# Transposed attention probabilities leave PSUM in parts of 1024 and 256 columns instead of 512 and 768

## The chip, the cores and the metric

The kernel runs on one core of one Trainium2 chip. The metric is device microseconds for one execution. Three executions of the kernel before took 451.67, 453.0 and 453.1 us; their median is 453.0 us.

## The reference

One transformer block on two images of 512 rows and width 256: a modulated layer norm, causal attention with 32 query heads and 8 key/value heads of 64, a second modulated layer norm, and a feed-forward part with eight low-rank experts, two of them chosen for each row. The part that matters here is the attention:

```python
logits = jnp.einsum('bhqd,bhkd->bhqk', q, k) * scale
logits = jnp.where(causal, logits, jnp.finfo(dtype).min)
attn = jax.nn.softmax(logits, axis=-1)
out = jnp.einsum('bhqk,bhkd->bhqd', attn, v)
```

There are 2 x 32 = 64 heads to go through, each with 512 queries and up to 512 keys. Arithmetic is kept close to float32 by splitting each operand into a float16 high part and a float16 low part, and multiplying high by high, high by low and low by high.

## The kernel before, in words

Every engine has its instruction order written out by hand, and semaphores are the only thing that ties the engines together. The attention is a software pipeline over **periods** n = -3 to 63. One head has 1280 probabilities per partition, since the causal triangle in tiles of 128 has 4 + 3 + 2 + 1 = 10 tiles: query tile 3 has 512 columns, tile 2 has 384, tile 0 has 128 and tile 1 has 256. `ROW_OFF` lays them out as [tile 3 | tile 2, tile 0 | tile 1] at columns 0, 512, 896 and 1024, that is, over three PSUM banks of 512 columns each (`PT_BANK` is bank 2, so banks 2, 3 and 4).

In period n each engine does this, in this order:

- **PE** (TensorE): `transpose_probs(n+1)`, ten transposes of 128 x 128 into banks 2 to 4 (L574); `values(n)`, thirty small products (L598 to L602); `scores(n+2, 2)`; a step of a projection (L489 to L491); `scores(n+3, 0)`; from n = 10 on in even periods `output(n)`, twelve products of the output projection (L489 to L491 on `oT`), which wait for `normed` where they share the bank of `values` (all even periods to 50, and 56); further projection steps; `scores(n+3, 1)` (all scores are L555 and L557).
- **ACT** (ScalarE): `probs_high(n+1, 0)` and `probs_high(n+1, 1)`, which copy the two parts of the transposed probabilities out of PSUM as float16 (L1036, tile `ph`); `exps(n+2)`, four exponentials for the tiles 3, 2, 0, 1 (L1029); then whatever other copies are due: `raw` (L1023), `on_h` (L1043), `w_h` (L993), `rot` (L1008).
- **DVE** (VectorE): `row_max(n+2, 0)`; in odd periods an addition of the output projection; `row_max(n+2, 1)`; `probs_low(n+1, 0)`, which computes the float16 remainder of part 0 from PSUM and `ph` (L1392, tile `pl`); `norm(n)`, a reciprocal and a multiplication that read the products of `values(n)` and signal `normed` (L1401, L1405); `row_max(n+2, 2)` (L1384, 256 columns); `probs_low(n+1, 1)`.
- **POOL** (GpSimd) forms other low parts and the rotary embedding; **SP** issues DMAs.

The three pieces of `scores` and of `row_max` for a head are 0: tile 3, 1: tiles 2 and 0, 2: tile 1. They use two banks in turn, so a piece of scores waits until the reduction two pieces earlier has read its bank: `scores(n+3, 1)` waits for `row_max(n+2, 2)`.

Around the change these semaphores matter. `pt_done` tells ACT that the transposes of a part are there. `ph_ready` tells DVE that ACT has copied a part. `pl_ready` tells PE that DVE has read a part, so its banks may be written again, and that `values` may start. Below, t is the time since a period's first transpose.

Of the kernel before, what the change touches and what calls it, by code (L numbers as in the profile page):

```python
# [33 lines left out]
PROBS = 1280  # L34
FILLS = ([3], [2, 0], [1])

PARTS = (slice(0, 512), slice(512, PROBS))

# [79 lines left out]
def wait(eng, sem, value):  # L120

    if value < 1:
        return
    eng.wait_ge(sem, value)
# [8 lines left out]
def block_kernel(nc, x, chunks, cos, sin, cT, wmod, gateT, out, spill, gate_rows):  # L133
    ctx = ExitStack()
    with ctx:
# [312 lines left out]
        def _(pe):  # L448
# [113 lines left out]
            def transpose_probs(m):  # L562

                wait(pe, pl_ready, 2 * m - 1)
                if m == 0:
                    pe.wait_ge(raw_out, 2)
                    pe.wait_ge(vl_ready, 2)
                for i, qt in enumerate((3, 2, 0, 1)):
                    if i == 1:
                        wait(pe, pl_ready, 2 * m)  # L570
                    pe.wait_ge(exp_done, 4 * m + i + 1)
                    for kt in range(qt + 1):
                        c = ROW_OFF[qt] + kt * P
                        mm = pe.transpose(ps[:, PT_BANK + c // 512, c % 512:c % 512 + P], prob[:, m % 2, c:c + P], ident[:, :])  # L574
                    if i in (0, 3):
                        mm.then_inc(pt_done, 1)

            def values(m):
# [91 lines left out]
            for n in range(FIRST_PERIOD, HEADS):  # L670
# [3 lines left out]
                if 0 <= n + 1 < HEADS:  # L674
                    transpose_probs(n + 1)
# [275 lines left out]
        def _(act):  # L951
# [80 lines left out]
            def probs_high(m, part):  # L1032
                act.wait_ge(pt_done, 2 * m + part + 1)
                wait(act, pv_done, m - 1)
                c = PARTS[part]
                act.activation(ph[:, m % 2, c], ps[:, PT_BANK:PT_BANK + 3, :].rearrange("p a b -> p (a b)")[:, c],  # L1036
# [220 lines left out]
        def _(dve):  # L1257
# [131 lines left out]
            def probs_low(m, part):  # L1389
                dve.wait_ge(ph_ready, 2 * m + part + 1)  # L1390
                c = PARTS[part]
                dve.scalar_tensor_tensor(out=pl[:, m % 2, c],  # L1392
# [567 lines left out]
```

## Time and profile before

| what | value |
|---|---|
| three executions | 451.67, 453.0, 453.1 us (median 453.0) |
| span of the profiled execution | 447.9 us |
| what lies around the span (453.0 - 447.9; no own time of the profiled execution is shown) | 5.1 us |
| PE busy | 427.4 us, 95% of the span |
| DVE busy | 359.7 us, 80% |
| ACT busy | 349.4 us, 78% |
| POOL busy | 342.2 us, 76% |

Times are microseconds from the start of the span. An engine works through its instructions in order. An instruction's row in the timeline has its start, its duration, its engine, line, operation and tiles; equal neighbours are merged with a count (x10), and brackets give idle time of the engine just before it and what ended it. Back-to-back rows may overlap by about 0.1 us, as the next one starts while the last results are written. Groups list the mean duration in ns of all instructions of one form. "PEld" is PE's loading of weights, which overlaps its products.

### The profile page before, as it was taken

The numbers are of one execution on the slowest core, as the hardware profiler recorded it, in microseconds if no ns is written. First come the engines' busy times: TensorE is split into PE (matmuls) and PEld (weight loads), VectorE is DVE, ScalarE is ACT, GpSimd is POOL, SyncE is SP. The second block draws the span as 40 slices with busy tenths as digits, with TensorE's granted clock in tenths as the row PEclk, the third lists the DMA queues.
The fourth block names the chain that finished last, engine by engine and source line by source line (L and its number), as shares of the span: only waits on it lengthen the run. The fifth ranks groups of instructions, "written<-read, shape, count | busy, mean of one in ns | idle before, by whom it ended". The sixth has DMA issues, their size and how long they took to land.

```text
span 447.9 us, 12339 instructions
## 1 busy us (share of the span) xinstructions
PE 427.4 (95%) x4513; PEld 308.2 (69%) x4513; DVE 359.7 (80%) x995; ACT 349.4 (78%) x643; POOL 342.2 (76%) x305
## 2 busy tenths in 40 slices
PE   8989999899999999999999999998999989999994
PEld 4557777687877888778788787886866444554563
DVE  5978798688898889888888998998866778545567
ACT  4688999889899899989989979989846456743441
POOL 5677999997699986769999896874324894486692
PEclk9999999999999999999999999999999999999999
DMA  8466426658132694334349332257110000000001
GB/s 288 153 204 200 135 60 187 141 149 211 26 119 65 186 224 140 100 71 133 95 130 212 98 95 61 84 158 129 25 25 0 1 1 2 0 1 0 25 23 49
DMA packets 57020, 44.86 MB, mean 100 GB/s; under 512 B 35768, under 2 KB 48512, under 8 KB 56960
## 3 DMA queue, kind: packets, MB, share of 16 engines
q1 hardware_dynamic: 56352, 43.41, 35.9%
q8 instruction: 37, 0.61, 0.5%
q10 hardware_dynamic: 608, 0.66, 0.4%
q14 instruction: 23, 0.19, 0.1%
HBM read 23.93 MB, written 11.54 MB: 79 GB/s over the span
## 4 chain that ended last, share of the span: by engine, by line
PE 66%; POOL 12%; DVE 7%; issue 5%; ACT 4%; DMA 3%; SPq 2%; DVEq 0%; ACTq 0%; POOLq 0%
PE ps L574 11%; PE ps L489 10%; PE ps L491 9%; PE ps L490 9%; PE ps L555 5%; PE ps L557 5%; PE ps L820 3%; PE ps L598 3%; PE ps L602 3%; PE ps L600 3%; POOL raw L1686 2%; POOL rot L1686 2%; PE ps L850 2%; POOL rot L1705 2%; POOL on_l L1710 1%
## 5 line engine op out<-in xcount | busy, mean ns | idle before, releaser
L1392 DVE SCALAR_TENSOR_TENSOR pl<-ps,ph 128x512 f16<-128x512 f32 (+1 forms) x128 | 105.1, 821 | 21.9 <-ACT ph L1036 18.5
L1029 ACT ACTIVATE prob<-prob,least 128x512 f32<-128x512 f32 (+3 forms) x256 | 122.5, 554 | 0.0
L1384 DVE CUSTOM_DVE_ANT_0 prob<-ps,causal 128x512 f32<-128x512 f32 (+3 forms) x256 | 117.4, 484 | 5.1 <-PE ps L557 3.9
L1036 ACT ACTIVATE ph<-ps 128x512 f16<-128x512 f32 (+1 forms) x128 | 86.8, 700 | 20.2 <-PE ps L574 17.9
L574 PE MATMUL ps<-ident,prob 128*128 128x128 f32 x640 | 81.8, 274 | 0.7 <-DVE pl L1392 0.6
L555 PE MATMUL ps<-kT_h,qT 128*128 128x512 f16 (+3 forms) x256 | 76.2, 300 | 3.6 <-DVE least L1384 2.7
L574 PEld LDWEIGHTS ps<-ident,prob 128*128 128x128 f32 x640 | 68.9, 141 | 1.9 <-DVE pl L1392 1.3
L557 PE MATMUL ps<-kT_l,qT 128*128 128x512 f16 (+3 forms) x256 | 69.7, 299 | 0.0
L598 PE MATMUL ps<-vh,ph 128*128 128x65 f16 x640 | 64.9, 195 | 0.4 <-DVE pl L1392 0.4
L600 PE MATMUL ps<-vl,ph 128*128 128x64 f16 x640 | 64.9, 193 | 0.0
L602 PE MATMUL ps<-vh,pl 128*128 128x65 f16 x640 | 64.8, 193 | 0.0
L598 PEld LDWEIGHTS ps<-vh,ph 128*128 128x128 f16 x640 | 59.1, 97 | 0.7 <-DVE pl L1392 0.7
L600 PEld LDWEIGHTS ps<-vl,ph 128*128 128x128 f16 x640 | 58.7, 99 | 0.7
L602 PEld LDWEIGHTS ps<-vh,pl 128*128 128x128 f16 x640 | 58.8, 98 | 0.0
L1710 POOL TENSOR_TENSOR on_l<-on,on_h 128x512 f16<-128x512 f32 x31 | 36.1, 1164 | 26.1 <-ACT on_h L1043 26.1
L489 PE MATMUL ps<-hT_h,w_h 128*128 128x512 f16 x128 | 48.5, 379 | 0.3 <-DVE tm L1518 0.2
L491 PE MATMUL ps<-hT_h,w_l 128*128 128x512 f16 x128 | 48.5, 379 | 0.0
L490 PE MATMUL ps<-hT_l,w_h 128*128 128x512 f16 x128 | 48.5, 379 | 0.0
L1675 POOL TENSOR_TENSOR w_l<-wst,w_h 128x512 f16<-128x512 f32 x30 | 35.0, 1169 | 13.4 <-ACT w_h L993 11.0
L1705 POOL TENSOR_TENSOR rot<-rot 128x1024 f16<-128x1024 f32 x18 | 38.5, 2141 | 4.1 <-ACT rot L1008 4.1
L1686 POOL TENSOR_TENSOR raw<-raw,sin_sb 128x1024 f32<-128x1024 f32 x17 | 40.4, 2375 | 0.0
L1762 POOL TENSOR_TENSOR av_l<-av,av_h 128x512 f16<-128x512 f32 x20 | 27.7, 1388 | 16.6 <-ACT av_h L1169 16.5
(224 smaller groups left out, 998.7 us busy)
## 6 DMA issues: line engine op xcount, KB each, us to landing
spill<-rot SPq DMA_DIRECT2D x20, 512.0 KB, 3.2
wst<-chunks SPq DMA_DIRECT2D x30, 256.0 KB, 4.2
qT<-spill SPq DMA_DIRECT2D x15, 512.0 KB, 3.6
kT_h<-spill SPq DMA_DIRECT2D x6, 256.0 KB, 3.8
xs<-x SPq DMA_DIRECT2D x2, 512.0 KB, 5.7
oT<-wmod SPq DMA_DIRECT2D x2, 512.0 KB, 8.8
raw<-chunks SPq DMA_DIRECT2D x4, 256.0 KB, 4.8
out<-xs SPq DMA_DIRECT2D x4, 256.0 KB, 2.1
```

Of the source, the lines that this page charges most:

```text
L489: pe.matmul(o, lh, rh, start=first, stop=False)
L490: pe.matmul(o, lh, rl, start=False, stop=False)
L491: return pe.matmul(o, ll, rh, start=False, stop=last)
L555: pe.matmul(ps[:, bank, off:off + w], qT[:, q_slot(u, j), c], kT_h[:, sg % 2, kv, 0:w], start=True, stop=False)
L557: mm = pe.matmul(ps[:, bank, off:off + w], qT[:, q_slot(u, j), c], kT_l[:, sg % 2, kv, 0:w], start=False, stop=True)
L574: mm = pe.transpose(ps[:, PT_BANK + c // 512, c % 512:c % 512 + P], prob[:, m % 2, c:c + P], ident[:, :])
L598: pe.matmul(ps[:, PV_BANK, at:at + HD + 1], ph[:, m % 2, c:c + P], vh[:, sg % 2, kt, kv, :], start=first, stop=False)
L600: pe.matmul(ps[:, PV_BANK, at:at + HD], ph[:, m % 2, c:c + P], vl[:, sg % 2, kt, kv, :], start=False, stop=False)
L602: mm = pe.matmul(ps[:, PV_BANK, at:at + HD + 1], pl[:, m % 2, c:c + P], vh[:, sg % 2, kt, kv, :], start=False, stop=last)
L1029: act.activation(prob[:, m % 2, c], prob[:, m % 2, c], ACT.Exp, bias=least[:, m % 2, qt:qt + 1], scale=-1.0).then_inc(exp_done, 1)
L1384: ins = dve.tensor_tensor_reduce(prob[:, m % 2, at:at + w], ps[:, bank, off:off + w], causal[:, S - w:S], -1.0 / HD ** 0.5, 3.0e38, ALU.ad ...
L1392: dve.scalar_tensor_tensor(out=pl[:, m % 2, c], in0=ps[:, PT_BANK:PT_BANK + 3, :].rearrange("p a b -> p (a b)")[:, c], scalar=PROB_SCALE, ...
```

## The change

The boundary between the two parts of the probabilities in PSUM moves from column 512 to column 1024. Part 0 is now tiles 3, 2 and 0 (banks 2 and 3), part 1 is tile 1 alone (bank 4). `probs_high` and `probs_low` follow through `PARTS`. In `transpose_probs` the signal that part 0 is there moves from behind tile 3 (after four transposes) to behind tile 0 (after eight), and the wait for the release of part 1's bank moves from ahead of tile 2 to ahead of tile 1. No instruction is added or taken away, and no DMA.

```diff
-PARTS = (slice(0, 512), slice(512, PROBS))
+PARTS = (slice(0, 1024), slice(1024, PROBS))
...
                 for i, qt in enumerate((3, 2, 0, 1)):
-                    if i == 1:
+                    if i == 3:
                         wait(pe, pl_ready, 2 * m)
                     pe.wait_ge(exp_done, 4 * m + i + 1)
                     for kt in range(qt + 1):
                         c = ROW_OFF[qt] + kt * P
                         mm = pe.transpose(ps[:, PT_BANK + c // 512, c % 512:c % 512 + P], prob[:, m % 2, c:c + P], ident[:, :])
-                    if i in (0, 3):
+                    if i in (2, 3):
                         mm.then_inc(pt_done, 1)
```

On PE, in `transpose_probs` of every head, the ten transposes stand in the same order and the waits among them move:

```order
 L574 MATMUL ps<-ident,prob 128x128 [waits exp_done,pl_ready]
 L574 MATMUL ps<-ident,prob 128x128 x3
-L574 MATMUL ps<-ident,prob 128x128 [waits exp_done,pl_ready]
-L574 MATMUL ps<-ident,prob 128x128 x2
-L574 MATMUL ps<-ident,prob 128x128 [waits exp_done] x2
+L574 MATMUL ps<-ident,prob 128x128 [waits exp_done]
+L574 MATMUL ps<-ident,prob 128x128 x2
+L574 MATMUL ps<-ident,prob 128x128 [waits exp_done]
+L574 MATMUL ps<-ident,prob 128x128 [waits exp_done,pl_ready]
 L574 MATMUL ps<-ident,prob 128x128
```

The second wait for `pl_ready` has moved from the fifth transpose to the ninth.

On ACT, an even period in the middle of the attention, first before:

```order
L1036 ACTIVATE ph<-ps 128x512 [waits pv_done,pt_done]
L1036 ACTIVATE ph<-ps 128x768 [waits pv_done,pt_done]
L1029 ACTIVATE prob<-prob,least 128x512 [waits maxed]
L1029 ACTIVATE prob<-prob,least 128x384 [waits maxed]
L1029 ACTIVATE prob<-prob,least 128x128 [waits maxed]
L1029 ACTIVATE prob<-prob,least 128x256 [waits maxed]
L993 ACTIVATE w_h<-wst 128x512 [waits ld_chunk1]
```

and now:

```order
L1036 ACTIVATE ph<-ps 128x1024 [waits pv_done,pt_done]
L1036 ACTIVATE ph<-ps 128x256 [waits pv_done,pt_done]
L1029 ACTIVATE prob<-prob,least 128x512 [waits maxed]
L1029 ACTIVATE prob<-prob,least 128x384 [waits maxed]
L1029 ACTIVATE prob<-prob,least 128x128 [waits maxed]
L1029 ACTIVATE prob<-prob,least 128x256 [waits maxed]
L993 ACTIVATE w_h<-wst 128x512 [waits ld_chunk1]
```

Only the widths of the first two have changed; the exponentials and the other copies stand where they stood.

On DVE, the piece of a period from `probs_low` of part 0 to `probs_low` of part 1, before:

```order
L1392 SCALAR_TENSOR_TENSOR pl<-ps,ph 128x512 [waits ph_ready]
L1401 RECIPROCAL rsum<-ps 128x4 [waits pv_done]
L1405 TENSOR_TENSOR on<-ps,rsum 128x4x64 [waits onl_ready,rsum_ready]
L1384 ISA prob,least<-ps,causal 128x256 [waits s_done]
L1384 ISA least 128x1
L1392 SCALAR_TENSOR_TENSOR pl<-ps,ph 128x768 [waits ph_ready]
```

and now:

```order
L1392 SCALAR_TENSOR_TENSOR pl<-ps,ph 128x1024 [waits ph_ready]
L1401 RECIPROCAL rsum<-ps 128x4 [waits pv_done]
L1405 TENSOR_TENSOR on<-ps,rsum 128x4x64 [waits onl_ready,rsum_ready]
L1384 ISA prob,least<-ps,causal 128x256 [waits s_done]
L1384 ISA least 128x1
L1392 SCALAR_TENSOR_TENSOR pl<-ps,ph 128x256 [waits ph_ready]
```

The long instruction now stands ahead of `norm` and of the reduction of 256 columns, the short one behind them.

## Rows read from the trace of the kernel before

**Rows 1.** The page's chain that ended last, shares of the span by engine.

```profile
PE 66%; POOL 12%; DVE 7%; issue 5%; ACT 4%; DMA 3%; SPq 2%; DVEq 0%; ACTq 0%; POOLq 0%
```

**Rows 2.** Groups by form: count, busy us, mean ns of one, idle before.

```profile
L1392 DVE SCALAR_TENSOR_TENSOR pl<-ps,ph 128x768 f16<-128x768 f32 x64 | 60.9, 951 | 0.0
...
L1036 ACT ACTIVATE ph<-ps 128x768 f16<-128x768 f32 x64 | 51.8, 809 | 2.9 <-PE ps L574 1.1
...
L1392 DVE SCALAR_TENSOR_TENSOR pl<-ps,ph 128x512 f16<-128x512 f32 x64 | 44.2, 691 | 21.9 <-ACT ph L1036 18.5
...
L1036 ACT ACTIVATE ph<-ps 128x512 f16<-128x512 f32 x64 | 37.9, 592 | 17.3 <-PE ps L574 16.8
...
L1029 ACT ACTIVATE prob<-prob,least 128x256 f32<-128x256 f32 x64 | 32.0, 500 | 0.0
...
L1008 ACT ACTIVATE rot<-rot 128x1024 f16<-128x1024 f32 x18 | 18.9, 1049 | 2.5 <-POOL rot L1700 2.4
...
L1341 DVE TENSOR_TENSOR rot<-ps,cos_sb 128x1024 f32<-128x1024 f32 x3 | 3.7, 1220 | 0.0
```

**Rows 3.** Timeline of PE: periods 35 and 36, later the start of periods 49, 50.

```profile
201.55 1.26 PE L574 MATMUL ps<-ident,prob 128*128 128x128 f32 x10
...
205.94 1.26 PE L574 MATMUL ps<-ident,prob 128*128 128x128 f32 x10
...
209.24 0.27 PE L489 MATMUL ps<-w_h,oT 128*128 128x256 f16 x1
...
210.99 0.61 PE L574 MATMUL ps<-ident,prob 128*128 128x128 f32 x4
...
267.93 1.26 PE L574 MATMUL ps<-ident,prob 128*128 128x128 f32 x10
...
271.67 0.50 PE L574 MATMUL ps<-ident,prob 128*128 128x128 f32 x3
```

**Rows 4.** Timeline of ACT, period 35.

```profile
202.19 1.47 ACT L1036 ACTIVATE ph<-ps 128x512 f16<-128x512 f32 x2 [0.23 <-PE ps L574]
203.55 1.91 ACT L1029 ACTIVATE prob<-prob,least 128x512 f32<-128x512 f32 x4
```

**Rows 5.** Timeline of DVE, period 35.

```profile
202.82 0.69 DVE L1392 SCALAR_TENSOR_TENSOR pl<-ps,ph 128x512 f16<-128x512 f32 x1
203.76 0.18 DVE L1401 RECIPROCAL rsum<-ps 128x4 f32<-128x4 f32 x1 [0.24 <-PE ps L602]
203.98 0.42 DVE L1405 TENSOR_TENSOR on<-ps,rsum 128x256 f32<-128x256 f32 x1
204.32 0.42 DVE L1384 CUSTOM_DVE_ANT_0 prob<-ps,causal 128x256 f32<-128x256 f32 x1
204.66 0.08 DVE L1384 DVE_READ_ACCUMULATOR2_ANT least<- 128x1 f32 x1
```

**Rows 6.** Timeline of DVE and PE at the end of period 2.

```profile
48.02 0.41 DVE L1384 CUSTOM_DVE_ANT_0 prob<-ps,causal 128x256 f32<-128x256 f32 x1
...
48.50 0.34 PE L555 MATMUL ps<-kT_h,qT 128*128 128x384 f16 x1 [0.68 <-DVE least L1384]
...
48.95 1.18 PE L574 MATMUL ps<-ident,prob 128*128 128x128 f32 x9
```

**Rows 7.** Timeline of DVE and PE in period 14.

```profile
104.72 0.42 DVE L1405 TENSOR_TENSOR on<-ps,rsum 128x256 f32<-128x256 f32 x1
...
106.96 0.50 PE L574 MATMUL ps<-ident,prob 128*128 128x128 f32 x3
```

**Rows 8.** Timelines of the head: ACT around period 1's end, PE at periods 1, 11.

```profile
39.97 1.26 PE L574 MATMUL ps<-ident,prob 128*128 128x128 f32 x10
...
43.78 0.58 ACT L1023 ACTIVATE raw<-ps 128x512 f32<-128x512 f32 x1
...
46.25 1.28 ACT L1036 ACTIVATE ph<-ps 128x512 f16<-128x512 f32 x2
...
87.88 1.26 PE L574 MATMUL ps<-ident,prob 128*128 128x128 f32 x10
```

## Prediction

> **What bounds the kernel now.** I read the chain that ended last first: two thirds of it are PE, and DVE and ACT together have 11% [rows 1]. So PE sets the time, and a change on ACT or DVE counts where it makes PE wait. Then the timelines of two neighbouring periods in the middle, 35 and 36, engine by engine. PE goes from its first transpose at 201.55 to that of the next period at 205.94, which is 4.39 us, and from there to 210.99, which is 5.05 us with the output projection, which starts at t = 3.30 [rows 3]. Written as t from the first transpose, the other engines stand so in period 35. ACT's first `ph` starts at 0.64, when four transposes are done; the second follows at 1.30 (the pair ends at 2.11 and the second takes 0.81); the four exponentials go from 2.00 to 3.91 [rows 2, 4]. DVE's first `pl` starts at 1.27, 0.04 us after its `ph` ended; `norm` starts at 2.21 and idles 0.24 us before that for PE's last value product, it ends at 2.85; the reduction of 256 columns starts at 2.77 and the second `pl` at 3.11 [rows 5]. PE needs two of these in the same period: in even ones `normed` (2.85) for the output projection at 3.30, and in all the 256-column reduction for `scores(n+3, 1)`, which PE issues 0.45 us (48.95 - 48.50 [rows 6]) before the next first transpose, at 3.94. So there are margins of some 0.4 and 0.7 us.
>
> What happens when a margin is used up also stands in the trace, in periods where ACT came late. Period 2: the reduction starts at 48.02, PE idles 0.68 us for it, and the next first transpose comes at 48.95, 0.93 us behind the start of the reduction [rows 6]. I call this **the odd rule**. Period 14: `norm` ends at 105.14 and the next first transpose comes at 106.96, 1.82 us later (a short wait, twelve products, the scores) [rows 7]. This is **the even rule**.
>
> **The change, part by part.** *Durations.* No row has the new widths of these instructions. ACT's copies take 592 and 809 ns for 512 and 768 columns, so 217 ns per 256 columns; the line gives 1.03 us for 1024 and 0.38 for 256. The copy of 1024 columns `rot` takes 1.05, which is the upper end for it. DVE's take 691 and 951 ns; the line gives 1.21 and 0.43, and a DVE instruction of 1024 columns out of PSUM takes 1.22 [all rows 2]. For the short ones the ends are nothing and the 512-column rows (0.59 and 0.69). I take the line; between its ends the long pair moves by 0.03 us. Neither engine gets more or less work.
>
> *Part 0 is later.* ACT's first `ph` now waits for eight transposes, ten of which are issued in 1.1 us: 0.44 later, t = 1.08. It ends at 2.11, `pl` starts at 2.14. Back-to-back DVE rows overlap by 0.08 us (203.98 + 0.42 against 204.32), so `norm`, queued behind `pl` on DVE, starts at 3.27 instead of 2.21, ends at 3.91 (+0.64 as in rows 5), and the 256-column reduction starts at 3.83 (+0.56) instead of 2.77. Both are 1.06 us later, more than both margins.
>
> *Odd periods* then last 3.83 + 0.93 = 4.76 us instead of 4.39: **+0.37**. *Even periods with the output projection* last 3.91 + 1.82 = 5.73 instead of 5.05: **+0.68**; the odd rule would give 4.76 there and is hidden. From period 11 to 48 there are 19 of each: 7.0 + 12.9 = 19.9 us.
>
> *ACT behind it.* The exponentials start at 1.08 + 1.03 + 0.38 - 2 x 0.11 (the overlap of ACT's rows, 203.66 against 203.55 [rows 4]) = 2.27. Three are done by 3.7, the fourth waits for the reduction (3.83 + 0.42, about 4.28), takes 0.50, and other copies start at 4.67 instead of 3.8. In an odd period there are 4.76 + 1.08 - 4.67 = 1.17 us for them before the next `ph` is late, in an even one 2.1. In the head four such copies (`raw`, `on_h`, `w_h`, `rot`) take 46.25 - 43.78 = 2.47 us [rows 8], of which `rot` has 0.94 and the others half a microsecond each. Two fit into an odd period, `rot` as a third doesn't: 1.95 - 1.17 = 0.78 late, in four odd periods (17, 25, 33, 41), and the next even period is longer by that. With 0.36 after periods 11 and 13, less 0.5 that even periods wait today, **+3.3**.
>
> *The head*, periods 1 to 10, takes 87.88 - 39.97 = 47.9 us now [rows 8]; POOL carries the chain there. Five odd periods at 4.76 make 23.8. By their counts in the program (four, three, three, four and five copies, `rot` among the first and the last) and these durations ACT has 2.47, 1.53, 1.53, 2.06 and 3.0 us of other copies in them, so the `ph` of the five even ones are 1.30, 0.36, 0.36, 0.89 and 1.84 late. By the odd rule 2 and 4 last 6.06 and 5.12, 6 and 8 with four more transposes (0.44) 5.56 and 6.09, and 10 by the even rule 7.57: 30.4. Together 54.2, **+6.3**, and +1.3 ahead of period 1 by the odd rule. POOL's own work isn't longer and gets slack. If POOL hid all of it, the head would cost 1.3.
>
> *The tail*, from period 49: projections have run out, so odd periods last about 3.75 (271.67 - 267.93 = 3.74 [rows 3]) and go to 4.76; six of them, **+5.9** (the last are a little longer today). The even ones to 60 go up by 0 to 1.0 each, together 3.8, and the last head ends 0.9 later: **+4.7**.
>
> *Costed at nothing:* the second wait for `pl_ready`, now at the ninth transpose. The short `pl` ends at 4.17 + 0.43 = 4.60, the ninth transpose comes at 4.76 + 0.88; without that cover it would cost the difference. No queue of DMAs is passed by anything. The feed-forward part is unchanged.
>
> **Sum:** 19.9 + 3.3 + 7.6 + 10.6 = 41.4 us. It is made against a span of 447.9 us; what lies around the span (5.1) stays, so the median of 453.0 goes to **494.4 us**, 9% slower.
>
> The Trainium skill (Perfetto Trace Analysis, Optimizing Scalar/DVE Operations) says that grouping into larger operations helps an engine that is saturated, and that breaking instructions up lets work end sooner where an engine isn't saturated but leaves bubbles on others. By its second half the sum above holds, by its first there would be a small gain. DVE's 21.9 us of idle time ahead of the 512-column `pl` [rows 2] speak for the second.
>
> **The rivals.** *Only the bare waits* (15%): POOL hides the head but for 1.3, ACT's late copies find room, the tail gives 8. 19.9 + 1.3 + 8 = 29, so 482 us. For it: POOL has 12% of the chain. Against: the copies were counted one by one.
>
> *ACT's lateness runs on* (12%): it isn't worked off in even periods, as these lose the margin to waits for a projection or for POOL. Then a further 0.4 us in some 40 periods, 16 us: 510. For it: ACT has little room. Against: even periods have 2.1 us, and at most 1.5 is due.
>
> *Faster* (1%): today ACT starts its second `ph` 0.66 us behind the first, waiting for PE, though 0.48 (0.59 - 0.11) would do. After the change both run back to back, and ACT is through 0.18 us sooner relative to its start, 11 us in 64 heads: 442. It decides only if ACT, and not DVE's order, sets the period, that is if the last exponential does not wait. Against it: that exponential needs the reduction behind `norm`, at 4.28, when ACT is ready at 3.7.
>
> *Hidden after all* (2%): `norm` and the reduction aren't needed so soon, PE runs on into other work: 453. Against it: in periods 2 and 14 PE did wait.
>
> *The change doesn't do what it says:* the order of instructions shows the new widths and waits in every head, so no chance is given to it.
>
> **How the numbers follow.** Forecast 70%, the rest as above. The range from 480 to 508 us holds the forecast with its errors (0.1 us in each of 63 periods is 6 us), the bare waits and half of the running lateness. The measurement can tell about 0.3% (1.4 us) from no change: faster 0.01, within it 0.02, slower 0.97.
>
> **What would show it.** In the changed profile `ph` of 1024 columns takes about 1.03 us and starts at t = 1.08 where ACT is free; `pl` of 1024 takes 1.21 and starts at 2.14; `norm` ends at 3.91; period lengths of 4.76 and 5.73 alternate in the middle. The waits of PE for `least` (L1384) and for `on` (L1405) grow to some 15 us each (19 x 0.37 with head and tail, 19 x 0.68 with the same), and DVE enters the chain. It would be wrong if periods stay at 4.39 and 5.05, or if PE waits for something else, `pl` or `prob` above all.

## The result and the profile after

The changed kernel takes **494.31 us** (median of four executions, 492.38 to 495.13), the kernel before beside it 453.05 (four, 451.67 to 453.17). The ratio is **1.093**, 95% interval 1.0892 to 1.0969: slower by 9%, and 0.1 us from the forecast of 494.4. That it came so close is luck: two terms of the forecast were off by nearly the same amount with opposite signs, which the third section takes apart.

The profiled execution took 495.13 us with a span of 493.3. The page's busy times, the granted clock by slices and the chain that ended last:

```profile
PE 437.6 (89%) x4513; PEld 308.5 (63%) x4513; DVE 357.1 (72%) x995; ACT 352.0 (71%) x643; POOL 342.3 (69%) x305
...
PEclk9997999999999999999999999999999999999999
...
PE 17%; DVE 4%; issue 2%; ACT 1%; DVEq 0%; ACTq 0%
```

DVE, ACT and POOL have the work that they had before, within 3 us; PE shows 10 us more, in part because its clock was lower in two stretches, to which I come below, and in part because a product's row stands at its full length where the next product has to wait and no longer overlaps it: in periods 35 and 36 PE is busy 4.57 and 5.22 us instead of 4.39 and 5.05, with the same products. The rest of the 45 us is waits. The chain here covers only a quarter of the span (its shares add to 24%), so it says nothing of the attention and can't be laid beside [rows 1].

The groups by form (count, busy us, mean ns of one, idle before):

```profile
L1392 DVE SCALAR_TENSOR_TENSOR pl<-ps,ph 128x1024 f16<-128x1024 f32 x64 | 78.4, 1225 | 72.0 <-ACT ph L1036 71.9
...
L1036 ACT ACTIVATE ph<-ps 128x1024 f16<-128x1024 f32 x64 | 65.3, 1020 | 37.1 <-PE ps L574 36.4
...
L1029 ACT ACTIVATE prob<-prob,least 128x256 f32<-128x256 f32 x64 | 32.5, 508 | 31.3 <-DVE least L1384 31.3
...
L1392 DVE SCALAR_TENSOR_TENSOR pl<-ps,ph 128x256 f16<-128x256 f32 x64 | 26.8, 418 | 0.0
...
L1036 ACT ACTIVATE ph<-ps 128x256 f16<-128x256 f32 x64 | 24.2, 378 | 0.0
```

The two parts of `ph` take 1398 ns together, against 592 + 809 = 1401 before; those of `pl` 1643 against 1642 [rows 2]. What has grown stands on the right: DVE idles 71.9 us ahead of the long `pl` for ACT (18.5 before [rows 2]), and the 256-column exponential now waits for DVE's reduction, 31.3 us in all, which it never did [rows 2].

How this reaches PE, in periods 35 and 36. PE:

```profile
229.24 1.26 PE L574 MATMUL ps<-ident,prob 128*128 128x128 f32 x10
...
233.55 0.34 PE L555 MATMUL ps<-kT_h,qT 128*128 128x384 f16 x1 [0.19 <-DVE least L1384]
...
234.00 1.26 PE L574 MATMUL ps<-ident,prob 128*128 128x128 f32 x10
...
237.96 0.28 PE L489 MATMUL ps<-w_h,oT 128*128 128x256 f16 x1 [0.50 <-DVE on L1405]
```

ACT and DVE in period 35:

```profile
230.32 1.30 ACT L1036 ACTIVATE ph<-ps 128x1024 f16<-128x1024 f32 x2 [1.01 <-PE ps L574]
231.50 1.51 ACT L1029 ACTIVATE prob<-prob,least 128x512 f32<-128x512 f32 x3
233.53 0.51 ACT L1029 ACTIVATE prob<-prob,least 128x256 f32<-128x256 f32 x1 [0.51 <-DVE least L1384]
```

```profile
231.38 1.22 DVE L1392 SCALAR_TENSOR_TENSOR pl<-ps,ph 128x1024 f16<-128x1024 f32 x1 [1.01 <-ACT ph L1036]
232.52 0.17 DVE L1401 RECIPROCAL rsum<-ps 128x4 f32<-128x4 f32 x1
232.73 0.42 DVE L1405 TENSOR_TENSOR on<-ps,rsum 128x256 f32<-128x256 f32 x1
233.07 0.41 DVE L1384 CUSTOM_DVE_ANT_0 prob<-ps,causal 128x256 f32<-128x256 f32 x1
```

As t from 229.24: `ph` 1.08, `pl` 2.14, `norm` 3.28 to 3.91, the reduction 3.83, the scores that wait for it 4.31, the next first transpose 4.76. Before, the same marks stood at 0.64, 1.27, 2.21 to 2.85, 2.77 and 4.39 [rows 3 to 5]. DVE has nothing to do from 230.37, when the last reduction read by `least` ends, until 231.38: it waits for ACT's `ph`, and nothing behind that wait can pass it. The products that `norm` needs are there at about t = 2.2, as before, but `norm` starts at 3.28. In the even period PE stands 0.50 us at the output projection for `on`. Over the whole kernel, in the list of waits (us in total, times, the longest):

```profile
PE ps L555 <- DVE least L1384: 18.6, 35, 2.2
PE ps L489 <- DVE on L1405: 17.9, 22, 2.3
```

### The profile page after: what moved, and what is told of

Its sections match the earlier page's. It is cut to its first block and busy times, and to the rows that moved or that the text cites. A ratio compares the mean times of both kernels' runs of the same rounds, so it can differ in the third digit from the quotient of the medians.

```text
span 493.3 us, 12339 instructions
## 1 busy us (share of the span) xinstructions
PE 437.6 (89%) x4513; PEld 308.5 (63%) x4513; DVE 357.1 (72%) x995; ACT 352.0 (71%) x643; POOL 342.3 (69%) x305
## 5 line engine op out<-in xcount | busy, mean ns | idle before, releaser
L1392 DVE SCALAR_TENSOR_TENSOR pl<-ps,ph 128x1024 f16<-128x1024 f32 (+1 forms) x128 | 105.1, 821 | 72.0 <-ACT ph L1036 71.9
L1029 ACT ACTIVATE prob<-prob,least 128x512 f32<-128x512 f32 (+3 forms) x256 | 129.3, 560 | 31.3 <-DVE least L1384 31.3
L1036 ACT ACTIVATE ph<-ps 128x1024 f16<-128x1024 f32 (+1 forms) x128 | 82.9, 699 | 37.1 <-PE ps L574 36.4
L555 PE MATMUL ps<-kT_h,qT 128*128 128x512 f16 (+3 forms) x256 | 76.9, 303 | 19.8 <-DVE least L1384 18.6
L574 PE MATMUL ps<-ident,prob 128*128 128x128 f32 x640 | 83.1, 278 | 0.4 <-ACT prob L1029 0.4
L1710 POOL TENSOR_TENSOR on_l<-on,on_h 128x512 f16<-128x512 f32 x31 | 36.0, 1160 | 52.1 <-ACT on_h L1043 52.1
L574 PEld LDWEIGHTS ps<-ident,prob 128*128 128x128 f32 x640 | 71.1, 144 | 0.6 <-DVE pl L1392 0.6
L555 PEld LDWEIGHTS ps<-kT_h,qT 128*128 128x128 f16 x256 | 25.2, 98 | 46.2 <-DVE least L1384 33.6
L489 PE MATMUL ps<-w_h,oT 128*128 128x256 f16 x128 | 35.1, 275 | 18.4 <-DVE on L1405 17.9
```

The source lines that it names most:

```text
L489: pe.matmul(o, lh, rh, start=first, stop=False)
L555: pe.matmul(ps[:, bank, off:off + w], qT[:, q_slot(u, j), c], kT_h[:, sg % 2, kv, 0:w], start=True, stop=False)
L1029: act.activation(prob[:, m % 2, c], prob[:, m % 2, c], ACT.Exp, bias=least[:, m % 2, qt:qt + 1], scale=-1.0).then_inc(exp_done, 1)
L1392: dve.scalar_tensor_tensor(out=pl[:, m % 2, c], in0=ps[:, PT_BANK:PT_BANK + 3, :].rearrange("p a b -> p (a b)")[:, c], scalar=PROB_SCALE, ...
```

## The experiments

The theory: nothing is slower but what stands *behind* the long `pl` in DVE's order, and PE waits for two of these, `norm` and the reduction of 256 columns. Its rivals: the later `ph` delays ACT and PE by itself; a long instruction costs PE time through its width or through the bank that it holds. The order of DVE around the long `pl` can be changed without touching the parts, so both, one, or the other of the two were put ahead of it. In the text, "odd" and "even" are periods in the middle of the attention, from one first transpose to the next; the changed kernel has 4.75 and 5.72 there, the kernel before 4.39 and 5.05.

**both_first.** Both go ahead of the long `pl`:

```diff
-                if 0 <= n + 1 < HEADS:
-                    probs_low(n + 1, 0)
                 if n >= 0:
                     norm(n)
                 if 0 <= n + 2 < HEADS:
                     row_max(n + 2, 2)
+                if 0 <= n + 1 < HEADS:
+                    probs_low(n + 1, 0)
```

> The changed kernel (parts of 1024 and 256), with DVE's norm and the 256-column reduction moved ahead of the first pl. Theory (what costs is what is queued behind the wide pl on DVE): norm ends at t = 2.85 and the reduction starts at 2.77 again, so odd periods in the middle last 4.39 us and even ones 5.05; pl of 1024 then runs 3.11 to 4.32 and the next transposes find it just done. In the tail, where periods were 3.75, it holds them at about 4.4 (+6 us), the head loses 1 to 2: about 460 us. Rival (the late, wide read of PSUM itself holds PE, whatever stands behind it): 494 us, periods of 4.76 and 5.73.

Measured: 454.03 us against 450.25 for the kernel before on the same chip, ratio 1.0091 (1.0065 to 1.0117). All but a tenth of the loss is gone, with the same parts and widths. (The kernel before took 453.05 beside the result above, so these runs are compared with it by their ratios.) PE, periods 35 and 36, and DVE behind the reduction:

```profile
201.06 1.26 PE L574 MATMUL ps<-ident,prob 128*128 128x128 f32 x10
...
205.45 1.30 PE L574 MATMUL ps<-ident,prob 128*128 128x128 f32 x10
```

```profile
203.82 0.41 DVE L1384 CUSTOM_DVE_ANT_0 prob<-ps,causal 128x256 f32<-128x256 f32 x1
...
204.16 1.55 DVE L1392 SCALAR_TENSOR_TENSOR pl<-ps,ph 128x1024 f16<-128x1024 f32 x2
```

The odd period is 4.39 again, with the reduction at t = 2.76 as before; the even one is 5.09 for 5.05. Now the long `pl` ends last: it starts at 3.10, so it ends at about 4.33, just ahead of the transposes of the next head, which write the banks that it reads. In this kernel's list of waits it is what PE waits for longest:

```profile
PE ps L574 <- DVE pl L1392: 5.7, 12, 0.7
```

Where a period was shorter than that, it is now as long: from period 49 on the odd ones, 3.7 us before [rows 3], last 4.4 (the first of them 4.9). This stretch (periods 49 to 61) is 4.6 us longer than in the kernel before; of the others, the middle is 1.5 longer and what lies ahead of it 1.4 shorter. I expected some 460, 7 us above the 453.0 that I reckoned from, and it is 4 us above the kernel before beside it; the head, which I had left partly lengthened, came back whole.

**norm_first.** Only `norm` goes ahead; the reduction stays behind.

```diff
-                if 0 <= n + 1 < HEADS:
-                    probs_low(n + 1, 0)
                 if n >= 0:
                     norm(n)
+                if 0 <= n + 1 < HEADS:
+                    probs_low(n + 1, 0)
                 if 0 <= n + 2 < HEADS:
                     row_max(n + 2, 2)
```

> The changed kernel with DVE's norm alone moved ahead of the first pl; the 256-column reduction stays behind it. Theory of two separate rules: even periods go back to 5.05 us (normed ends at 2.85), odd ones stay long, 4.83 us (pl starts at 2.77, the reduction at 3.90, plus 0.93); in all about 481 us. Rival (one cause for both kinds of period): both kinds go back or both stay, 455 or 494 us.

Measured: 471.16 us, ratio 1.0476 (1.0444 to 1.0508). PE, periods 35 and 36:

```profile
201.15 1.26 PE L574 MATMUL ps<-ident,prob 128*128 128x128 f32 x10
...
205.52 0.34 PE L555 MATMUL ps<-kT_h,qT 128*128 128x384 f16 x1 [0.26 <-DVE least L1384]
...
205.97 1.04 PE L574 MATMUL ps<-ident,prob 128*128 128x128 f32 x8
```

The odd period stays long (205.97 - 201.15 = 4.82), the even one is 5.05 again, as expected. The total is 10 us below what I expected, 3 of them because the kernel before takes 450.25 here and not the 453.0 that I reckoned from. For the rest, the head lost only 2.5 us instead of the 7.1 of the changed kernel, and the even periods behind the copy of `rot` stayed at 5.05.

**max_first.** Only the reduction goes ahead, `norm` stays behind.

```diff
+                if 0 <= n + 2 < HEADS:
+                    row_max(n + 2, 2)
                 if 0 <= n + 1 < HEADS:
                     probs_low(n + 1, 0)
                 if n >= 0:
                     norm(n)
-                if 0 <= n + 2 < HEADS:
-                    row_max(n + 2, 2)
```

> The changed kernel with DVE's 256-column reduction alone moved ahead of the first pl; norm stays behind both. Theory of two separate rules: odd periods in the middle go back to 4.39 us, even ones get longer than in the changed kernel, 6.43 us (the reduction waits for its scores until about 2.5, pl starts at 2.84, norm ends at 4.61, plus 1.82); in all about 492 us, much like the changed kernel, but with quite other periods. Rival (one cause for both kinds): both kinds change the same way.

Measured: 492.09 us, ratio 1.0926 (1.0897 to 1.0954). PE, periods 35 and 36:

```profile
225.06 1.26 PE L574 MATMUL ps<-ident,prob 128*128 128x128 f32 x10
...
229.45 1.26 PE L574 MATMUL ps<-ident,prob 128*128 128x128 f32 x10
...
234.20 0.28 PE L489 MATMUL ps<-w_h,oT 128*128 128x256 f16 x1 [1.28 <-DVE on L1405]
...
235.96 0.71 PE L574 MATMUL ps<-ident,prob 128*128 128x128 f32 x5
```

The mirror image: the odd period is whole (4.39), the even one 6.51, with 1.28 us of wait for `on`. It is longer than in the changed kernel (5.72) because DVE now idles ahead of the reduction for its scores, and the long `pl` and `norm` stand behind that:

```profile
232.03 0.42 DVE L1384 CUSTOM_DVE_ANT_0 prob<-ps,causal 128x256 f32<-128x256 f32 x1 [0.65 <-PE ps L557]
```

So each of the two waits is the cause in its own kind of period, and curing one alone cures that kind alone.

**late_signal.** The kernel before, parts 512 and 768, but its first signal comes after eight transposes, as in the changed kernel.

```diff
-                    if i in (0, 3):
+                    if i in (2, 3):
                         mm.then_inc(pt_done, 1)
```

> The kernel before (parts of 512 and 768) with one edit: the signal that part 0 is there comes after eight transposes instead of four, so the first ph starts 0.44 us later, at t = 1.08, but is as short as before. Theory: pl starts at 1.71, norm ends at 2.96 and the reduction starts at 2.88, both within PE's margins, so periods stay at 4.39 and 5.05; the tail gains 0.06 each, ACT's lateness costs 1 to 3 us: 454 to 457 us. Rival (the later signal is what costs, not the width of what follows): half of the 41 us or more, 473 us and up.

Measured: 453.32 us, ratio 1.0073 (1.0047 to 1.0099). DVE, period 35, and PE's first transposes:

```profile
206.16 0.69 DVE L1392 SCALAR_TENSOR_TENSOR pl<-ps,ph 128x512 f16<-128x512 f32 x1 [0.58 <-ACT ph L1036]
206.77 0.17 DVE L1401 RECIPROCAL rsum<-ps 128x4 f32<-128x4 f32 x1
```

```profile
204.45 1.26 PE L574 MATMUL ps<-ident,prob 128*128 128x128 f32 x10
...
208.84 1.26 PE L574 MATMUL ps<-ident,prob 128*128 128x128 f32 x10
```

`pl` starts 0.44 us later (t = 1.71), yet `norm` starts at 2.32, only 0.11 later than before, as DVE idled ahead of it [rows 5]; and the period doesn't move: 4.39. The rest of the 1.06 us by which `norm` is late in the changed kernel is length: 0.43 on ACT's `ph` and 0.53 on DVE's `pl` [rows 2]. What the late signal does cost, 3 us of the 1 to 4 expected, is in periods where ACT was late anyway (18, 26, 34 and 42 go from 5.05 to 5.31) and, with 0.9 us, from period 49 on. Period 10 goes from 7.41 to 9.02 in the profiled execution, but not by the signal: its output projection starts 5.6 us into it in both kernels. From there to the next first transpose PE takes 3.4 us instead of 1.8, busy all the time, at half the clock (columns: stretch, its length, busy us and instructions of PE, PEld, DVE, ACT, POOL, granted clock, DMA share, GB/s):

```profile
86.60:89.99 3.39, 3.38 (x16) 2.30 (x17) 2.19 (x6) 1.67 (x4) 3.39 (x3) 0.51 1.00 263
```

**last_exp.** The changed kernel, with the 256-column exponential, which waits for the late reduction, moved behind ACT's other copies.

```diff
-                    exps(n + 2, (3, 2, 0, 1))
+                    exps(n + 2, (3, 2, 0))
...
+                if 0 <= n + 2 < HEADS:
+                    exps(n + 2, (1,))
```

> The changed kernel with the fourth exponential of a period, which waits for the 256-column reduction, moved on ACT behind the other copies (raw, on_h, w_h, rot). Theory (the wait of ACT for that reduction makes the next ph late and adds some 7 us, mostly in the head and in even periods behind a rot): even periods 18, 26, 34, 42 and 50 go from 6.52 to about 5.9 us, 12 and 14 from 6.09 to 5.73, the plain ones stay at 4.75 and 5.72; about 487 us, 1.4% under the changed kernel. Rival (ACT's wait is covered, all of the slowdown is PE's direct waits for DVE): no change, 494 us.

Measured: 487.2 us, ratio 1.0821 (1.0784 to 1.0858). ACT, period 25 into 26:

```profile
172.83 0.63 ACT L1043 ACTIVATE on_h<-on 128x512 f16<-128x512 f32 x1
173.35 1.06 ACT L1008 ACTIVATE rot<-rot 128x1024 f16<-128x1024 f32 x1
174.30 0.51 ACT L1029 ACTIVATE prob<-prob,least 128x256 f32<-128x256 f32 x1
174.70 1.30 ACT L1036 ACTIVATE ph<-ps 128x1024 f16<-128x1024 f32 x2
```

The copies run while the reduction is made, and the exponential doesn't wait. The even periods behind `rot` go from 6.52 to 5.90, period 14 from 6.09 to 5.72, and the plain ones stay at 4.75 and 5.72; period 12 missed, with 5.98 for some 5.73. So ACT's lateness is a term of its own beside the two waits of PE. How large it is can't be read from the ratios 1.093 and 1.082 alone, as the clock differs: the profiled execution here had a granted clock of 1.000, the changed kernel's had 0.990. From the first transpose of period -1 to that of period 62 it is 9.2 us shorter than the changed kernel's (327.4 for 336.6), and 3.7 of these are the clock's, by the working in the next section, which leaves 5.5.

**one_part.** One part of 1280 columns, one signal after ten transposes.

```diff
-PARTS = (slice(0, 1024), slice(1024, PROBS))
+PARTS = (slice(0, PROBS),)
...
-                    if i in (2, 3):
+                    if i == 3:
                         mm.then_inc(pt_done, 1)
```

> The change carried further: one part of 1280 columns, so one ph, one pl, one signal after ten transposes, and one instruction less for each head on ACT and on DVE. Theory (odd rule and even rule, whatever makes the reduction and norm late): ph 1.30 to 2.54, pl 2.58 to 4.05, norm ends at 4.61 and the reduction starts at 4.53, so odd periods last 5.46 us and even ones 6.43, 0.7 more than in the changed kernel; about 535 us. Rival (fewer instructions on the engines that carry the wait pay back a part, or the cost was that of two unequal parts): 494 us or less.

Measured: 538.48 us, ratio 1.1952 (1.1904 to 1.2000); odd 5.45, even 6.42. The groups by form, and PE's two waits:

```profile
L1389 DVE SCALAR_TENSOR_TENSOR pl<-ps,ph 128x1280 f16<-128x1280 f32 x64 | 95.5, 1492 | 101.9 <-ACT ph L1034 101.9
...
L1034 ACT ACTIVATE ph<-ps 128x1280 f16<-128x1280 f32 x64 | 79.0, 1234 | 50.5 <-PE ps L572 50.5
```

```profile
257.11 0.34 PE L555 MATMUL ps<-kT_h,qT 128*128 128x384 f16 x1 [0.89 <-DVE least L1381]
...
262.22 0.28 PE L489 MATMUL ps<-w_h,oT 128*128 128x256 f16 x1 [1.19 <-DVE on L1402]
```

ACT and DVE have 64 instructions fewer each, and less work: 79.0 us of `ph` instead of 65.3 + 24.2. The kernel loses about as much again, through the same two waits, each 0.7 us longer in these periods. A part of it is a lower clock, 0.984 in the profiled execution.

Before the change the parts were 512 and 768; the longer the part that `norm` and the reduction stand behind, 512, 1024, 1280, the longer the time: 1, 1.093 and 1.195 times the kernel before. The Trainium skill (Perfetto Trace Analysis, Optimizing Scalar/DVE Operations) has it that breaking an instruction up can let work end sooner when the engine isn't saturated and leaves bubbles on others; these three agree. both_first adds that the parts need not be smaller, if what PE waits for doesn't stand behind them.

## Why the prediction came out as it did

The first transposes of periods -1, 1, 11 and 49 divide the span; the fifth row is that of period 62, the last. In the changed kernel:

```profile
31.57 1.26 PE L574 MATMUL ps<-ident,prob 128*128 128x128 f32 x10
...
43.67 0.50 PE L574 MATMUL ps<-ident,prob 128*128 128x128 f32 x3
...
98.70 2.30 PE L574 MATMUL ps<-ident,prob 128*128 128x128 f32 x10
...
303.37 0.60 PE L574 MATMUL ps<-ident,prob 128*128 128x128 f32 x4
...
368.16 0.71 PE L574 MATMUL ps<-ident,prob 128*128 128x128 f32 x5
```

In the kernel before they come at 31.43, 39.97, 87.88, 267.93 and 323.14 (three of them in [rows 3, 8]). That gives, in us (0.1 more lies ahead of period -1):

| stretch | before | after | forecast | measured |
|---|---|---|---|---|
| periods -1 and 0 | 8.54 | 12.10 | +1.3 | +3.6 |
| head, 1 to 10 | 47.91 | 55.03 | +6.3 | +7.1 |
| middle, 11 to 48 | 180.05 | 204.67 | +19.9 + 3.3 | +24.6 |
| tail from 49, and all behind | 180.00 | 189.95 | +10.6 | +10.0 |
| span | 447.9 | 493.3 | +41.4 | +45.4 |

**The step that failed: what lies around the span.** I took 453.0 - 447.9 = 5.1 us and carried it over. The changed kernel's profiled execution shows 495.13 - 493.3 = 1.8 us, and 22 executions of the kernel before, beside the experiments, have 1.75 to 1.86. So the profiled execution of the kernel before was, by these, about 449.7 us long, 3.3 below the median that I set it against; I had mixed two executions. By the right step, a sum of 41.4 leads to 447.9 + 41.4 + 1.8 = 491.1, below all four executions of the changed kernel. The median agreed with 494.4 because the sum was also too small, by 4.0 against the profiled execution.

What the 3.3 us are stays open, as no clock is on record for the executions that gave 453.0. Where it is on record, length goes with it: of the 22 executions, the nine with a granted clock of 1.00 took 448.8 to 451.1 us, and the three with 0.991 or 0.992 took 452.0 to 452.6. So both medians may hold falls of the clock, and then the two errors are one: at full clock the changed kernel's span grows by 45.4 - 3.7 = 41.7 us (the next paragraph), and the sum, made from an attention at full clock, had 41.4.

**Of the 4.0 us, most is TensorE's clock.** Columns: stretch, its length, busy us (and instructions) of PE, PEld, DVE, ACT, POOL, granted clock, DMA share, GB/s. The changed kernel:

```profile
31.50:37.20 5.70, 4.03 (x29) 3.11 (x28) 2.39 (x9) 4.78 (x9) 5.00 (x3) 0.89 0.68 211
37.20:41.00 3.80, 3.80 (x40) 3.74 (x41) 2.49 (x9) 1.75 (x3) 3.58 (x3) 0.50 0.68 226
...
90.00:98.70 8.70, 6.30 (x70) 5.00 (x71) 5.10 (x18) 7.07 (x13) 5.08 (x4) 0.93 0.54 139
98.70:104.30 5.60, 5.59 (x62) 4.75 (x61) 3.33 (x10) 3.14 (x7) 5.46 (x4) 0.81 0.78 228
```

0.50 is the lower level, 1.2 GHz. Period 0 begins at 37.26, and ten transposes take 2.37 us in it and 2.30 in period 11, instead of 1.26: `ph`, `pl` and the reduction are late by that too. With the offsets of a period at full clock, period 0 would have lasted 4.76 and lasted 6.41, and 11 would have lasted 4.76 and lasted 5.63. Period 10 by the even rule would have had 7.57 and had 8.18, and the eight products of 128x2 ahead of period 0, which took 1.00 us before, took 1.62. Together 1.6 + 0.9 + 0.6 + 0.6 = 3.7 us. The attention of the kernel before ran at 1.00, so no row of it gave a price for this. Another execution of the changed kernel with a clock of 0.997 had a span of 490.6, 2.7 below the profiled one. That the change *brings* the fall isn't shown: late_signal, with the parts of the kernel before, had one in period 10, and in last_exp PE was busy even less in the same stretch, and the clock stayed at 1.00:

```profile
31.50:37.20 5.70, 3.92 (x33) 3.04 (x32) 2.62 (x9) 4.87 (x10) 5.14 (x3) 1.00 0.68 208
```

The Trainium skill (Perfetto Trace Analysis, Matmul Optimizations) says that the matmul engine scales power with its utilization, so that matmuls should run back to back. The changed kernel's fall behind 4.03 busy us of 5.70 fits that; last_exp, with 3.92 of 5.70 and no fall, does not.

**Waits that I missed: periods 21, 6 and 8.** I listed what needs `normed` as the output projection in even periods. In period 21 the transposes of the gate (L692) need it too:

```profile
157.45 0.27 PE L692 MATMUL ps<-ident,g_abs 128*8 128x128 f32 x1 [0.93 <-DVE on L1405]
```

The period goes from 4.53 to 5.59 where the odd rule gave 4.76. The sum had 0.4 us for it and it lost 1.1, so 0.7 are missing. In periods 6 and 8 the transposes of the second layer norm's rows (L480) need it as well: PE waits 1.30 and 1.82 us there, and the periods last 5.69 and 6.21 where the odd rule with four more transposes gave 5.56 and 6.09, 0.25 together. The trace of the kernel before showed all three. In the list of who waited for `norm`'s multiplication (L1405; us, times), the weight loads of these transposes stand with waits of their own:

```profile
  PEld ps L480: 2.1, 2
...
  PEld ps L692: 0.4, 1
```

So period 21 had no margin in the kernel before, where it lasted 4.53 and its neighbours 4.39. Against these and the clock stands the tail, 0.6 us shorter than the sum had it.

**What held.** The durations from the line: 1.03, 0.38, 1.21, 0.43 forecast, 1.020, 0.378, 1.225, 0.418 measured. The offsets in the period: `ph` 1.08, `pl` 2.14, `norm` 3.28 to 3.91 and the reduction 3.83, all within 0.01 of the forecast. The odd rule: 4.75 for 4.76. The even rule: 5.72 for 5.73. ACT's lateness: the even periods behind `rot` (18, 26, 34, 42) last 6.52, which is 5.72 and 0.80, for 0.78 forecast; in the head the `ph` of periods 2, 4, 6, 8 and 10 are 1.33, 0.38, 0.38, 0.90 and 1.85 late (forecast 1.30, 0.36, 0.36, 0.89, 1.84). The periods -1 and 0 without the clock are 1.3 longer, as forecast. The signs: PE's waits for `least` and `on` are 18.6 and 17.9 us, "some 15 each" being a little low, as the head and the tail have more of them. The sign that DVE would enter the chain can't be read, the chain of this page being too short.

**The rivals.** POOL did not hide the head: it is 7.1 us longer, and POOL itself now waits 52.1 us for ACT's `on_h`. ACT's lateness doesn't run on: each odd period behind a late even one begins with `ph` at 1.08, but for 11, whose transposes ran at the lower clock. Back-to-back parts on ACT came true (the second `ph` starts 0.92 behind the first without a gap) and gave nothing, since the exponential of 256 columns waits for the reduction behind them: 62 of 64 times.

## What to carry to other kernels

When a boundary between two pieces of an eviction moves, the total work is the same, and the price is that of what stands behind the first piece on its in-order engine: list these instructions, who waits for each (all of them, also the rare ones like the gate here, which the profile lists), and the margin of each. If a longer piece is wanted, move the short instructions that others wait for ahead of it; here that took the loss from 41 us to 4. And set a sum of durations against the own time of the execution that they come from; the median of others can be some microseconds away.

## What the runs showed of the hardware beside this

ACT's copies out of PSUM (`ph`) and DVE's `pl`, which reads PSUM too, follow one line each from half a bank to two and a half: ACT 378, 592, 809, 1020 and 1234 ns for 256, 512, 768, 1024 and 1280 columns, DVE 418, 691, 951, 1225 and 1492. Those that cross one bank boundary (768 and 1024) or two (1280) lie within 5 ns of the line of the others and so pay nothing visible for it, and by that line each separate one costs some 165 ns (ACT) or 150 ns (DVE) beyond its columns, of which 0.11 and 0.08 us overlap with the next. Why TensorE's clock falls for 3 to 7 us in one execution's attention, and not in that of another kernel with as little work of PE in the same stretch, stays unexplained.
